# A four-layer cross-attention kernel: 32 idle products instead of 48 at the start, one mask tile made later, and other accumulation banks for one pair of heads

### Which function is being tuned?

```python
# layer 0: self-attention (causal mask), cross-attention (cross mask), MLP
def attention(q, k, v, mask):
    scores = jnp.einsum('bhqd,bhkd->bhqk', q, k) / jnp.sqrt(jnp.float32(HD))
    scores = scores * mask - 10000.0 * (1.0 - mask)
    probs = jax.nn.softmax(scores, axis=-1)
    return jnp.einsum('bhqk,bhkd->bhqd', probs, v)
x = hidden_states + attn_out;  x = x + cross_out
return x + gelu(layernorm(x) @ w1 + b1) @ w2 + b2
# layer 1: RWKV block (token shift, recurrent state, channel mixing)
# layer 2: two cross-attentions (16 heads of 128) and an MLP
def _cross_attention(q_in, kv_in, ...):
    ...
    weights = jax.nn.softmax(jnp.einsum('bqhk,bthk->bhqt', qh, kh) / scale, axis=-1)
    ctx = jnp.einsum('bhqt,bthk->bqhk', weights, vh).reshape(b, q_len, H * K)
    return ctx @ wo + bo
x = res + _cross_attention(layer_norm(x), xf_1, ...)
x = res + _cross_attention(layer_norm(x), xf_2, ...)
return x + (gelu(layer_norm(x) @ w_fc1 + b_fc1) @ w_fc2 + b_fc2)
# layer 3: cross-attention (16 heads of 16, key mask) and an MLP
```

### What does the change do?

The first edit sets the number of idle transposes to 32. The second moves GpSimd's `a_pair`, and its waits for the rows and the masks from memory, from ahead of the first stage into the last piece of the third chunk of the self-attention. The third gives the weighed values of the last two heads of `cross2` banks from `FOUR`, the ring that the MLP takes its banks from in the same stretch; the ring's counter is set to 0 at the start of each MLP.

```diff
-WARM = 48
+WARM = 32
@@ tensor engine, mlp(m), ahead of its steps
+                    ring["n"][FOUR] = 0
                     for n in range(CHUNKS * MT):
@@ tensor engine, cross2
-                    def weigh(n):
+                    def weigh(n, among=RING):
                         pe.wait_ge(S["l2_PT"], 2 * n + 2)
                         pe.wait_ge(S["l2_v"], NT * (n // HV + 1))
-                        b = take(pe, ("pv2", n), "l2_c", n + 1)
+                        b = take(pe, ("pv2", n), "l2_c", n + 1, among)
@@ tensor engine, cross2, its last pieces (beside the first steps of mlp(1))
                     for i in both:
-                        weigh(i)
+                        weigh(i, FOUR)
                     yield
                     project(NH - 2)
@@ GpSimd, attention(a0, parts), at the end of each step
+                        if p == 3 and ai == 2:
+                            pool.wait_ge(s_rows, 16)
+                            pool.wait_ge(s_masks, 3 * 16)
+                            G.tensor_scalar(a_pair, m_pair, 10000.0, -10000.0, ALU.mult, ALU.add).then_inc(S["masks_ready"], 1)
+                            pool.wait_ge(S["masks_ready"], 2)
                         yield 1
@@ GpSimd, ahead of the first stage
                 bias(0)
-                pool.wait_ge(s_rows, 16)
-                pool.wait_ge(s_masks, 3 * 16)
-                G.tensor_scalar(a_pair, m_pair, 10000.0, -10000.0, ALU.mult, ALU.add).then_inc(S["masks_ready"], 1)
-                pool.wait_ge(S["masks_ready"], 2)
                 run([attention(0, ...
```

### Where does the old version spend its time?

How to read it: one execution, slowest core, us unless ns; L and a number is a source line. 1 busy time by engine, 2 the same in 40 slices (tenths; PEclk the granted TensorE clock), 3 DMA queues, 4 the chain that set the end, 5 groups by cost and what they waited for, 6 DMA issues and landing times.

```text
span 1922.0 us, 37707 instructions
## 1 busy us (share of the span) xinstructions
PE 1846.4 (96%) x14320; PEld 1501.0 (78%) x14320; DVE 1112.3 (58%) x2100; ACT 1045.5 (54%) x1949; POOL 999.4 (52%) x1140
## 2 busy tenths in 40 slices
PE   7999999989996999999999999999999999999999
PEld 5777789534454788888888888888888888977798
DVE  4666656389989555444444445444444546756574
ACT  4566543434344655666656656556566564346542
POOL 6777741376654544654544545445445444348530
PEclk9999999999998999999999999999999999999999
DMA  6000010000001222322332233223223310000001
GB/s 242 2 2 2 2 58 1 1 1 1 1 1 45 71 83 82 106 83 83 95 94 87 83 92 102 83 83 108 85 84 87 99 58 23 23 36 11 2 12 34
DMA packets 61841, 108.01 MB, mean 56 GB/s; under 512 B 7008, under 2 KB 42336, under 8 KB 60256
## 3 DMA queue, kind: packets, MB, share of 16 engines
q1 hardware_dynamic: 60784, 103.38, 17.3%
q10 hardware_dynamic: 880, 2.22, 0.3%
HBM read 103.47 MB, written 2.10 MB: 55 GB/s over the span
## 4 chain that ended last, share of the span: by engine, by line
PE 85%; DVE 6%; issue 4%; POOL 3%; ACT 2%; DMA 0%; DVEq 0%; SPq 0%; ACTq 0%; POOLq 0%
PE banks L864 18%; PE banks L935 9%; PE banks L892 9%; PE banks L629 7%; PE banks L646 7%; PE banks L471 7%; PE banks L924 6%; PE banks L905 3%; PE banks L480 3%; PE banks L553 2%; PE banks L528 2%; PE banks L539 2%; PE banks L510 2%; PE banks L465 2%; PE banks L913 1%
## 5 line engine op out<-in xcount | busy, mean ns | idle before, releaser
L2017 POOL TENSOR_TENSOR w_lo<-w2ring,w_hi 128x512 fp32r<-128x512 f32 x128 | 180.2, 1408 | 245.0 <-ACT w_hi L1147 245.0
L1840 DVE TENSOR_REDUCE nmax<-banks 128x4 f32<-128x260 f32 x128 | 54.2, 424 | 308.8 <-PE banks L905 308.8
L2100 POOL TENSOR_TENSOR wo_lo<-wo_ring,wo_hi 128x256 fp32r<-128x256 f32 x128 | 93.7, 741 | 238.6 <-ACT wo_hi L1355 238.5
L1828 DVE TENSOR_TENSOR v<-banks,dbv 128x512 f32<-128x512 f32 x128 | 88.6, 692 | 157.4 <-PE banks L892 157.3
L1355 ACT ACTIVATE wo_hi<-wo_ring 128x256 fp32r<-128x256 f32 x128 | 53.0, 417 | 186.4 <-PE banks L935 185.5
L935 PE MATMUL banks<-wo_hi,c_hi 128*128 128x256 f32 x512 | 147.3, 288 | 0.0
L935 PE MATMUL banks<-wo_lo,c_hi 128*128 128x256 f32 x512 | 144.9, 283 | 0.0
L935 PE MATMUL banks<-wo_hi,c_lo 128*128 128x256 f32 x512 | 144.7, 283 | 0.0
L1342 ACT ACTIVATE k<-banks,cols 128x512 f32<-128x512 f32 x128 | 88.2, 689 | 80.5 <-PE banks L864 80.5
L924 PE MATMUL banks<-PT,v 128*128 128x128 f32 x1024 | 124.7, 275 | 1.0 <-issue 0.8
L924 PEld LDWEIGHTS banks<-PT,v 128*128 128x128 f32 x1024 | 119.8, 192 | 1.7 <-issue 1.2
(11 more groups left out here) (236 smaller groups left out, 5421.7 us busy)
## 6 DMA issues: line engine op xcount, KB each, us to landing
w2ring<-in_w SPq DMA_DIRECT2D x128, 384.0 KB, 3.2
b2ring<-in_b SPq DMA_DIRECT2D x128, 128.0 KB, 3.9
wo_ring<-in_wo SPq DMA_DIRECT2D x128, 128.0 KB, 3.3
mlp_w<-in_mlp SPq DMA_DIRECT2D x6, 1024.0 KB, 7.5
wl<-in_wres SPq DMA_DIRECT2D x1, 2688.0 KB, 9.0
X<-in_x_in SPq DMA_DIRECT2D x4, 512.0 KB, 11.4
wb<-in_wres SPq DMA_DIRECT2D x2, 1024.0 KB, 11.4
ctxT<-in_ctx_in SPq DMA_DIRECT2D x4, 512.0 KB, 19.3
```

The costliest lines, as they stand in the source:

```text
L1828: V.tensor_tensor(v2[i], held(("v2", v, i)).rearrange("p (s d) -> p s d", s=HV), dbv, ALU.add).then_inc(S["l2_v"], 1)
L2017: G.tensor_tensor(w2_lo[:, n % 2, :], w2ring[:, n % HR, 0:2 * KT * P], w2_hi[:, n % 2, :].bitcast(f32), ALU.subtract).then_inc(S["l2_wlo"], 1)
L2100: G.tensor_tensor(wo_lo[:, n % 2, :], wo_ring[:, n % WR, :], wo_hi[:, n % 2, :].bitcast(f32), ALU.subtract).then_inc(S["l2_wolo"], 1)
```

### How fast was the old version?

| | |
|---|---|
| runs of the kernel | 1919.81, 1921.86, 1924.34 us |
| profiled execution, its own time | 1923.86 us |
| its span in the profile | 1922.0 us |
| mean granted clock of TensorE | 0.987 |
| TensorE (PE) busy | 1846.4 us, 96% |
| VectorE (DVE) busy | 1112.3 us, 58% |
| ScalarE (ACT) busy | 1045.5 us, 54% |
| GpSimd (POOL) busy | 999.4 us, 52% |
| chain of waits that ended last | PE 85%, DVE 6%, issue 4%, POOL 3%, ACT 2% |

### Faster or slower?

The edit hardly moved the run time (-0.23%).

Over 20 runs the changed kernel took 1918.18 us in the median (1915.39 to 1923.23); 20 runs of the kernel before beside them took 1923.39 us (1918.58 to 1928.26). The ratio is 0.9977, with a 95% interval from 0.9970 to 0.9984, so 3 to 6 us were gained. The kernel before was also timed beside the experiments, with medians of 1921.62 us (35 runs) and 1920.52 us (15 runs); against these the 1918.18 us are 3.4 and 2.3 us less, so the size of the gain is known only within some us. The profiled execution took 1919.72 us, with a span of 1917.9 us, 4.1 us less than before.

What follows compares the result with a forecast made beforehand. TensorE was taken to bound the kernel, busy for 96% of the span. The start's 1.7 us and the handover's 3.2 us sum to 4.9 us, so 1921.9 - 4.9 = 1917.0 us, range 1914.5 to 1921.0 us.

Steps and rivals of the forecast that it cites:

- the start: Start of the kernel: leaving out 16 idle transposes at 0.104 us each brings the first real work forward by 1.7 us.
- the handover: Layer 2's attention to its MLP: first down product starts at once in other banks; projection ends some 3.2 us earlier.
- The likeliest outcome named: Whole kernel: faster by over 0.2%, chance 0.57; within 0.2% had 0.38, slower by over 0.2% had 0.05.
- the clock's part: Behind the 2.20 us wait: the next 2.8 and 1.8 us ran at 0.52 and 0.80 of full clock, 1.7 us lost.
- That this shift reaches the end: From start to end of the kernel: the sum counts the start's 1.7 us in full within the 4.9 us.
- The mask edit: Start and third chunk, GpSimd: second chunk's norm can follow sooner; the moved 1.05 us of work is charged nothing.
- The strongest way to slower: First short waits: fewer idle transposes halve TensorE's clock, three projection groups take about 3.1 us more each, giving 1926 us.

Runs made afterwards that it cites:

- The handover alone: Kernel before with only the banks of the last pair's weighed values changed, 48 idle transposes and early mask kept: 1920.50 us median, ratio 0.9994.
- the start alone: Kernel before with only 32 idle transposes instead of 48 and the cross mask made in the third chunk: 1920.09 us median, ratio 0.9998.

### Why was the prediction right, and where its terms were off?

The kernel was forecast at 1917.0 us, a gain of 4.9 us, from two terms: the start and the handover from layer 2's attention to its MLP. It took 1918.18 us, against 1923.39 us for the kernel before in the same number of runs; by the ratio of 0.9977 the gain is 4.4 us. The likeliest outcome named, with a chance of 0.57, was a gain of over 0.2%; the interval of 0.9970 to 0.9984 reaches to both sides of that. The main cause is the handover, where 2.92 us are won in the trace. The earlier start brings the first scores 2.0 us forward on average, of which 1.1 us are left 27 us later.

- **The handover was to give 3.2 us.** It gave 2.92 us between two marks around it in the full change and 2.90 us with this edit alone. In all, the marks are 29.51 to 29.57 us apart in three executions with the old banks and 26.59 to 26.62 us in four with the new ones. The mechanism was the one named: the first down product of the MLP wanted the accumulation bank of the weighed values, and not their data. With the bank taken from the other ring, its wait of 2.20 us vanished, and 0.79 us of it came back as a wait of the projection for the values themselves, so 1.41 us of waiting are won. The other 1.51 us are clock. With 20 idle products put into the old wait, the down products started no sooner but ran at a granted clock of 1.00 instead of 0.52, and the stretch became 1.51 us shorter; 1.41 + 1.51 = 2.92. The prediction had put the clock's part at 1.7 us. It had the projection start 2.9 us earlier, from 1611.38 us, where in truth its second product began; the first began at 1611.18 us. And the projection starts 0.90 us behind the start of VectorE's operation on the low parts, not 0.76 us. So its start moves by 2.58 us, and the full clock behind it adds 0.34 us.
- **The start was to give 1.7 us.** The first scores began 2.16 us earlier in the full change. The 32 idle products took 5.57, 6.27 and 6.39 us in three executions and the 48 took 7.63, 8.09 and 8.42, so the mean difference is 2.0 us. Each three spread over 0.8 us, so this does not show that 16 times 0.104 us was too little. How long the slow pace at the beginning lasts varies by itself. The Trainium skill says so on its page "TensorE: Matmul & The Clock Gate", in "Part 1: The HAM clock gate": the number of slow products at the beginning changes from run to run. These executions agree.
- **That this shift reaches the end** was assumed, and the traces show it only in part. From the first scores to the third norm's first operation on GpSimd it took 27.15, 27.64 and 27.70 us in the three executions with 32 idle products and 26.61 to 26.63 us in the five with none, 48 or 144. In all eight TensorE waited 1.82 us there and its clock fell at some point behind that wait. In two of the three with 32 it fell at once (scores of 1.99 us instead of 1.10), in the third only 7 us later, behind two more waits of 1.25 and 0.79 us. Why the fall cost more in these three is not shown. So the mean lead of 2.0 us over the three executions with 48 is 1.1 us at that norm. Just ahead of the handover it is 1.8 us, but there the three with 48 lie 3.3 us apart. A delay is carried: with 144 idle products instead of 32 the kernel became 13.4 us slower (about 9 to 17) where 112 times 0.104 = 11.6 us were held back.
- **The mask edit was to cost and bring nothing.** With the mask left at the start, the kernel of 32 idle products had its first masking 0.32 us later, as much as its first transposes were late by chance. In its new place the mask takes 1.05 us at 97 us, and GpSimd is still idle for 0.50 us behind it. From the fourth norm to the fifth, GpSimd takes 28.17 us in the full change instead of 27.98, and from the fifth to the sixth 27.79 us instead of 27.99: what the mask holds back is made good at once.
- **The strongest way to slower**, that fewer idle products leave TensorE at half the pace in three groups of projections, did not happen at 32 in the first group: it took 3.67 us, as with 48. A small part of it did happen, as the fall of the clock behind a wait of 1.82 us took 0.5 to 1.1 us more than with 48. Its price of 3.1 us for a group rested on no row. With no idle products the first group took 6.01 us, 2.3 us more, and the kernel was about 5.4 us slower than with 32.

What stays open is how the gain divides over timed runs. The handover alone gave a ratio of 0.9994 (0.9982 to 1.0005), the start alone 0.9998 (0.9989 to 1.0007). Each fits its share from the traces (0.9985 and 0.9990) at the edge of its interval or inside it, but neither shows it, and together they give less than the full change does. The medians of the kernel before, 1920.52 to 1923.39 us in three groups of runs, differ by as much as either share. Against the full change's 1918.18 us the medians of the two halves, 1920.50 and 1920.09 us, lie 2.3 and 1.9 us higher. The traces show the two shares where they arise; the times alone do not. Of the four executions with the new banks, two lost 2.8 us of clock between the handover and the end, and of the three with the old banks and their wait none; that is too few to tell whether the new banks have a part in it. That the sum came out near the measured gain is in part luck: the handover's term was 0.3 us too large, and how much of the start's reached the end is not known better than 1 to 2 us.

### What carries over to other kernels?

When an engine waits, look at whether it wants data or only a buffer's release: here the product that waited 2.20 us needed nothing from the engine that held it, and another ring of banks removed the wait. Price a wait of TensorE with the slower products behind it, which doubled what this one cost beyond what could not be avoided (1.51 us of clock beside 1.41 us of waiting). A lead that an edit wins at the start has to be followed further: here half of it was gone 27 us later. Differences of 1 to 3 us in a kernel of 1920 us with a scatter of 10 us are better judged between two marks around the edit than by the difference of two spans.

### What did the runs show of the hardware?

The column of the granted clock does not show the slow pace at the very beginning. In the changed kernel 14 transposes took the 2.90 us from 6.1 to 9.0 us and 15 took the 1.50 us from 10.0 to 11.5 us, 0.207 against 0.100 us each, and the clock is given as 1.00 in both. Stretches of TensorE:

```profile
6.10:9.00 2.90, 2.90 (x14) 1.00 1.00 394
...
10.00:11.50 1.50, 1.50 (x15) 1.00 0.90 344
```

The clock fell behind the same waits in one execution and not in another. From 1720 to 1724 us the full change ran at 0.58 and from 1740 to 1744 us at 0.57; the kernel with the banks alone ran at 1.00 in both stretches, with waits of 1.97 and 1.11 us ahead of them, against 1.98 and 1.11 us in the full change. A wait of 2.2 us at the handover was followed by a clock of 0.52 to 0.54 in all three executions that had it, and one of 0.79 or 0.80 us by 1.00 in all four. Such falls, at places where neither kernel was edited, moved the lead of the changed kernel by up to 3 us in either direction.
